# Order of the first loads, and score weights of two heads taken beside their value products, in a graph attention and message passing kernel

### What does this kernel compute?

```python
h = relu(layernorm(x))                       # x: (8, 1024, 128)
# layer 0: attention over adj, 8 heads of 128
feat = (h @ fc_w + fc_b)                     # per head (1024, 128)
q, k = feat @ q_w + q_b, feat @ k_w + k_b
a = softmax(leaky_relu(q + k.T + (1 - adj) * NEG, 0.01))
x = x + sigmoid(concat_heads(a @ feat) @ fp_w + fp_b + h)
# layer 1: convolution of 17 taps, a Gaussian kernel times messages, a GRU cell
h = relu(layernorm(x))
x_conv = relu(bn(conv1d(relu(bn(conv1d(h, 1 tap))), 17 taps)) + h)
x_nmp  = exp(-dist(h @ w_se.T)) @ relu(h @ w_msg.T + b_msg)
x = x + gru([x_conv, x_nmp], h)
```

### What was edited?

Behind x, SyncE's queue now carries fc_t's two halves, then the rest of fp. ScalarE's queue carries, behind x's second half, the short columns and fp's first part. The buffer of fp's first part has the two columns k_w and q_w copied (by GpSimd) ahead of head 0's block and behind head 1's block, so that each of the two products of `first_value_weights` is 130 columns wide and yields a head's `w_val` and its two columns of `w_kq`; `score_weights(0)` then computes heads 2 and 3 only. `w_kq` is copied in two parts. Two small operations on the vectors k_w, q_w and their biases move from VectorE to GpSimd.

```diff
+        with nc.sbuf_tensor("fc_t", [P, H, D], F32) as fc_t, nc.sbuf_tensor("fp_kq", [P, 2 * (D + 2)], F32) as fp_kq, \
+                nc.sbuf_tensor("fp_rest", [P, H - 2, D], F32) as fp_rest:
...
-        w_first_ps = banks[:, 0, 0:2 * D]
+        w_first_ps = banks[:, 0, 0:2 * (D + 2)]
...
         def _(sp):
             load_x(sp, 0)
-            sp.dma_start(vecs[:, 0:VEC_FIRST], vecs_in[:, 0:VEC_FIRST]).then_inc(vecs_loaded[0], 16)
             sp.dma_start(half(fc_cols, 0), half(fc_t_in, 0)).then_inc(fc_loaded[0], 16)
-            sp.dma_start(fp_cols[:, 0:2 * D], fp_in[:, 0:2 * D]).then_inc(fp_loaded[0], 16)
             sp.dma_start(half(fc_cols, 1), half(fc_t_in, 1)).then_inc(fc_loaded[1], 16)
-            sp.dma_start(fp_cols[:, 2 * D:], fp_in[:, 2 * D:]).then_inc(fp_loaded[1], 16)
+            sp.dma_start(fp_rest_cols, fp_in[:, 2 * D:]).then_inc(fp_loaded[1], 16)
             sp.dma_start(vecs[:, VEC_FIRST + P:], vecs_in[:, VEC_FIRST:]).then_inc(vecs_loaded[1], 16)
...
             pool.wait_ge(consts_ready, 2)
+            pool.wait_ge(vecs_loaded[0], 16)
+            pool.tensor_copy(fp_kq[:, 0:2], vec("kq_w")).then_inc(kq_beside_fp, 1)
+            pool.tensor_copy(fp_kq[:, 2 + 2 * D:], vec("kq_w")).then_inc(kq_beside_fp, 1)
+            pool.tensor_scalar(kq_sum_rep[:, :], ones[:, :], vec("kq_w")[:, 0:1], vec("kq_w")[:, 1:2], ALU.mult, ALU.add)\
+                .then_inc(kq_sum_rep_ready, 1)
+            pool.tensor_tensor(qk_b_sum[:, :], vec("qk_b")[:, 0:1], vec("qk_b")[:, 1:2], ALU.add)\
+                .then_inc(kq_sum_rep_ready, 1)
             rstd(0, 0)
             rstd(0, 1)
-            pool.wait_ge(vecs_loaded[0], 16)
...
             def first_value_weights():
                 pe.wait_ge(fp_loaded[0], 16)
+                pe.wait_ge(kq_beside_fp, 2)
                 for h in range(2):
-                    last = pe.matmul(block(w_first_ps, h), fc_t[:, h, :], fp[:, h, :], start=True, stop=True)
+                    cols = slice(h * (D + 2), (h + 1) * (D + 2))
+                    last = pe.matmul(w_first_ps[:, cols], fc_t[:, h, :], fp_kq[:, cols], start=True, stop=True)
                 last.then_inc(w_product, 1)
...
             def score_weights(part):
                 pe.wait_ge(fc_loaded[part], 16)
-                for h in range(part * H // 2, (part + 1) * H // 2):
+                for h in range(max(part * H // 2, 2), (part + 1) * H // 2):
...
-            pe.wait_ge(w_kq_ready, 1)
+            pe.wait_ge(w_kq_ready, 2)
...
             load_x(act, 1)
+            act.dma_start(vecs[:, 0:VEC_FIRST], vecs_in[:, 0:VEC_FIRST]).then_inc(vecs_loaded[0], 16)
+            act.dma_start(fp_kq[:, 2:2 + 2 * D], fp_in[:, 0:2 * D]).then_inc(fp_loaded[0], 16)
...
             act.wait_ge(w_product, 1)
-            copy(w_val[:, 0:2, :].rearrange("p h d -> p (h d)"), w_first_ps).then_inc(w_val_ready, 1)
+            copy(w_val[:, 0:2, :].rearrange("p h d -> p (h d)"), w_first_ps[:, 2:2 + 2 * D]).then_inc(w_val_ready, 1)
+            w_kq_by_head = w_kq.rearrange("p (i h) -> p h i", i=2)
+            beside = bank_pair(0)[:, 0:4 * (D + 1)].rearrange("p (h c) -> p h c", h=2)[:, :, 0:2]
+            copy(w_kq_by_head[:, 0:2, :], beside).then_inc(w_kq_ready, 1)
             act.wait_ge(h0_turned, 2)
             act.activation(half(h0_t, 1), half(slot_b, 1), ACT.Relu).then_inc(h0_t_ready[1], 1)
             act.wait_ge(kq_product, 2)
-            copy(w_kq.rearrange("p (i h) -> p h i", i=2), w_kq_ps[:, :, 0:2]).then_inc(w_kq_ready, 1)
+            copy(w_kq_by_head[:, 2:H, :], w_kq_ps[:, 2:H, 0:2]).then_inc(w_kq_ready, 1)
...
             centre(0)
             centre(1)
-            dve.wait_ge(consts_ready, 1)
-            dve.wait_ge(vecs_loaded[0], 16)
-            dve.tensor_scalar(kq_sum_rep[:, :], ones[:, :], vec("kq_w")[:, 0:1], vec("kq_w")[:, 1:2], ALU.mult, ALU.add)\
-               .then_inc(kq_sum_rep_ready, 1)
-            dve.tensor_tensor(qk_b_sum[:, :], vec("qk_b")[:, 0:1], vec("qk_b")[:, 1:2], ALU.add)\
-               .then_inc(kq_sum_rep_ready, 1)
             moments(0, x_in, 0)
```

More of the change, by code:

```diff
@@ L146, in build @@
         b_gate = sb("b_gate", [P, 3])
-        with nc.sbuf_tensor("fc_t", [P, H, D], F32) as fc_t, nc.sbuf_tensor("fp", [P, H, D], F32) as fp:
+        with nc.sbuf_tensor("fc_t", [P, H, D], F32) as fc_t, nc.sbuf_tensor("fp_kq", [P, 2 * (D + 2)], F32) as fp_kq, \
+                nc.sbuf_tensor("fp_rest", [P, H - 2, D], F32) as fp_rest:
             pass
@@ L261, in build @@
         x_summed, ln_shift_ready = sem("x_summed"), sem("ln_shift_ready")
-        w_product, bout_product = sem("w_product"), sem("bout_product")
+        w_product, bout_product, kq_beside_fp = sem("w_product"), sem("bout_product"), sem("kq_beside_fp")
         kq_product, bias_product = sem("kq_product"), sem("bias_product")
@@ L352, in load_x @@
             eng.dma_start(x_in[:, span, :], x[:, span, :]).then_inc(x_loaded[part], 16)
+        fc_cols, fp_rest_cols = (buf.rearrange("p h d -> p (h d)") for buf in (fc_t, fp_rest))
         @blk.sync
@@ L356, in _ @@
             load_x(sp, 0)
-            sp.dma_start(vecs[:, 0:VEC_FIRST], vecs_in[:, 0:VEC_FIRST]).then_inc(vecs_loaded[0], 16)
-            fc_cols, fp_cols = (buf.rearrange("p h d -> p (h d)") for buf in (fc_t, fp))
             sp.dma_start(half(fc_cols, 0), half(fc_t_in, 0)).then_inc(fc_loaded[0], 16)
-            sp.dma_start(fp_cols[:, 0:2 * D], fp_in[:, 0:2 * D]).then_inc(fp_loaded[0], 16)
             sp.dma_start(half(fc_cols, 1), half(fc_t_in, 1)).then_inc(fc_loaded[1], 16)
-            sp.dma_start(fp_cols[:, 2 * D:], fp_in[:, 2 * D:]).then_inc(fp_loaded[1], 16)
+            sp.dma_start(fp_rest_cols, fp_in[:, 2 * D:]).then_inc(fp_loaded[1], 16)
             sp.dma_start(vecs[:, VEC_FIRST + P:], vecs_in[:, VEC_FIRST:]).then_inc(vecs_loaded[1], 16)
@@ L455, in other_value_weights @@
                 for h in range(first, end):
-                    last = pe.matmul(w_rest_ps[h // 6][:, (h - 2) % 4 * D:((h - 2) % 4 + 1) * D], fc_t[:, h, :], fp[:, h, :],
+                    last = pe.matmul(w_rest_ps[h // 6][:, (h - 2) % 4 * D:((h - 2) % 4 + 1) * D], fc_t[:, h, :], fp_rest[:, h - 2, :],
                                      start=True, stop=True)
@@ L1034, in sum_output_bias @@
                     dve.wait_ge(fp_acc_ready, h + 1)
-                    dve.scalar_tensor_tensor(out=fp_acc, in0=fp[:, h, :], scalar=vec("fcb")[:, h:h + 1], in1=fp_acc,
+                    dve.scalar_tensor_tensor(out=fp_acc, in0=fp_kq[:, 2 + h * D:2 + (h + 1) * D] if h < 2 else fp_rest[:, h - 2, :], scalar=vec("fcb")[:, h:h + 1], in1=fp_acc,
                                              op0=ALU.mult, op1=ALU.add).then_inc(fp_acc_ready, 1)
```

### What did one profiled run look like?

How to read it: one execution, slowest core, us unless ns; L and a number is a source line. 1 busy time by engine, 2 the same in 40 slices (tenths; PEclk the granted TensorE clock), 3 DMA queues, 4 the chain that set the end, 5 groups by cost and what they waited for, 6 DMA issues and landing times.

```text
span 198.8 us, 3857 instructions; the slowest of 8 cores (197.7 to 198.8 us)
## 1 busy us (share of the span) xinstructions
PE 193.1 (97%) x1549; PEld 186.1 (94%) x1549; DVE 171.2 (86%) x340; ACT 70.3 (35%) x161; POOL 10.2 (5%) x19
## 2 busy tenths in 40 slices
PE   7899999999999999999999999999999999999992
PEld 7889999999999999999999999999999999887891
DVE  0947999999999999999998697766889799999584
ACT  2509470400400404330130040004655994963441
POOL 1050000200000000000000050002020000000000
PEclk9999999999999999999999999999999999999998
DMA  5999398020301102003000000000211010000003
GB/s 145 246 321 346 142 294 295 7 109 0 105 3 57 49 3 102 7 0 105 5 0 0 3 0 0 3 0 0 32 17 22 11 20 12 3 0 0 0 0 106
DMA packets 8304, 12.78 MB, mean 64 GB/s; under 512 B 5152, under 2 KB 5984, under 8 KB 7648
## 3 DMA queue, kind: packets, MB, share of 16 engines
q1 hardware_dynamic: 8064, 12.26, 20.0%
q10 hardware_dynamic: 224, 0.30, 0.4%
HBM read 11.47 MB, written 0.56 MB: 60 GB/s over the span
## 4 chain that ended last, share of the span: by engine, by line
PE 93%; DMA 3%; SPq 1%; DVE 1%; ACT 0%; issue 0%
PE banks L576 58%; PE banks L624 9%; PE banks L676 6%; PE banks L694 4%; DMA fc_t<-in_fc_t 3%; PE banks L738 2%; PE banks L665 2%; PE banks L483 1%; PE banks L484 1%; PE banks L485 1%; PE banks L462 1%; PE banks L492 1%; PE banks L601 1%; PE banks L470 1%; PE banks L594 1%; PE banks L456 1%
## 5 line engine op out<-in xcount | busy, mean ns | idle before, releaser
L576 PE MATMUL banks<-values,ring 128*128 128x129 f32 x1024 | 116.4, 275 | 0.0
L576 PEld LDWEIGHTS banks<-values,ring 128*128 128x128 f32 x1024 | 115.3, 192 | 0.2 <-issue 0.2
L1071 DVE SCALAR_TENSOR_TENSOR ring<-r_row,p_col,adj_t 128x1024 f32<-128x1024 f32 (+2 forms) x72 | 70.9, 1042 | 6.3 <-PE banks L576 6.0
L801 ACT ACTIVATE values<-banks,v_scale 128x128 f32<-128x128 f32 x48 | 13.0, 381 | 31.3 <-PE banks L485 31.3
L1091 DVE SCALAR_TENSOR_TENSOR y<-banks,rden,y 128x128 f32<-128x128 f32 x64 | 17.5, 343 | 0.4
L744 ACT ACTIVATE values<-v_col 128x8 f32<-128x8 f32 x8 | 1.4, 211 | 32.4 <-PE banks L485 32.4
L1192 DVE TENSOR_TENSOR ring<-ring,adj_t 128x1024 f32<-128x1024 f32 x8 | 9.7, 1218 | 0.5 <-ACT ring L928 0.5
L744 ACT ACTIVATE kern_hi_tiles<-ring 128x1024 fp32r<-128x1024 f32 x8 | 8.5, 1058 | 4.3 <-DVE ring L1192 4.2
L1201 DVE TENSOR_TENSOR kern_lo_tiles<-ring,kern_hi_tiles 128x1024 fp32r<-128x1024 f32 x8 | 9.7, 1219 | 0.0
L624 PE MATMUL banks<-conv_hi 128*128 128x256 f32 (+1 forms) x34 | 8.4, 285 | 0.0
L624 PE MATMUL banks<-conv_hi,conv_lo 128*128 128x256 f32 (+1 forms) x34 | 8.3, 281 | 0.0
(11 more groups left out here) (222 smaller groups left out, 266.6 us busy)
## 6 DMA issues: line engine op xcount, KB each, us to landing
adj_t<-in_adj_t SPq DMA_DIRECT2D x4, 1024.0 KB, 14.1
r_row<-r_rows SPq DMA_DIRECT2D x7, 512.0 KB, 3.6
layer<-in_raw SPq DMA_DIRECT2D x1, 1472.0 KB, 9.7
fc_t<-in_fc_t SPq DMA_DIRECT2D x2, 256.0 KB, 5.8
out_t<-ring SPq DMA_DIRECT2D x4, 128.0 KB, 2.0
fp<-in_fp SPq DMA_DIRECT2D x1, 384.0 KB, 7.2
late<-in_late SPq DMA_DIRECT2D x1, 368.0 KB, 10.1
ring<-x_blocks SPq DMA_DIRECT2D x16, 20.0 KB, 1.9
```

The costliest lines, as they stand in the source:

```text
L576: last = pe.matmul(o_block(j, i), block(scores, first + i), values[h % 4][:, t, :], start=(t == 0 and i % 3 == 0), stop=(t == T - 1), skip ...
L801: act.activation(values[h % 4][:, t, 0:D], slot_b[:, (2 * i + h % 2) * D:(2 * i + h % 2 + 1) * D], ACT.Copy, scale=v_scale[:, t, h:h + 1]) ...
L1071: dve.scalar_tensor_tensor(out=scores, in0=rows, scalar=p_col[:, t, h:h + 1], in1=edges, op0=ALU.max, op1=ALU.mult).then_inc(tile_filled, 1)
```

### What were the times without the change?

| | |
|---|---|
| time, median of 3 runs | 201.15 us (200.87 to 203.79) |
| the profiled execution | 200.58 us |
| its span, slowest of 8 cores | 198.8 us (197.7 to 198.8) |
| TensorE matmul busy | 193.1 us (97%) |
| VectorE busy | 171.2 us (86%) |
| ScalarE busy | 70.3 us (35%) |
| GpSimd busy | 10.2 us (5%) |
| chain that ended last | PE 93%, DMA 3%, SyncE's queue 1%, DVE 1% |

### What was predicted before the run?

The prediction took the landing of fc_t's second half, then TensorE's own order, to bound the start; scores at 10.2 instead of 10.71 us would take 0.5 us off 201.15 us, giving 200.6 us, between 199.9 and 201.5 us.

### Did it help?

Change in run time: +1.3%.

| | before | changed |
|---|---|---|
| time, median (runs) | 201.17 us (6) | 204.53 us (6), 203.27 to 205.02 |
| profiled execution | 200.58 us | 204.59 us |
| spans of the 8 cores in it | 197.7 to 198.8 us | 198.3 to 202.8 us |
| ratio to before | | 1.0133, 95% interval 1.0072 to 1.0193 |

The kernel became slower by 1.3%, with an interval that leaves out 1; the forecast of 200.6 us with a range up to 201.5 us missed. Ratios leave out an execution in which one die was slower than the other at a lower clock, or which took over 1.5% more than the fastest execution of its kernel; medians take in every execution.

What follows compares the result with a forecast made beforehand.

Steps and rivals of the forecast that it cites:

- the wait for fc_t's second half: Ahead of the scores: TensorE idle 0.50 us until the load lands at 9.27 us; score weights, copy and scores hang on it.
- this half, issued 0.94 us sooner: First loads: fc_t's second half issued at about 1.7 instead of 2.64 us, landing 0.5 to 1.0 us sooner.
- the same bytes have to pass first: First loads: DMA engines 0.91 to 0.97 busy, so the landing gains only 0.5 to 1.0 us where both queues share them.
- TensorE's own order: After h0's last turn at 8.8 us: four heads of score weights end at 9.9 us, scores start at 10.2, not 10.71.
- The way to a longer time that was named: First loads: x shares engines, lands after 4.9 us, h0 and turns move back about 0.5 us; kernel takes 201.6 us.
- the moved small work, the extra copy and the 130-column products: Ahead of the scores: DVE's 0.49 us to idle GpSimd, ScalarE's 0.2 us copy ends early, TensorE drops about 0.5 us.

Runs made afterwards that it cites:

- the first four experiments: Changed kernel with all loads as before (1.0022); new loads alone in the kernel before (1.0151); changed with TensorE fed (1.0106); changed with fp's first part back (1.0010).

### Why was the prediction wrong?

The main cause of the slowdown is the new order of the first loads. With the short columns and fp's first part both on ScalarE's queue behind x, fp's first part lands 6.7 to 8.2 us after its issue (at 9.3 us on the median core, where it was there at 7.6 us before), and on some cores x lands late too (VectorE starts on it at up to 6.5 us). TensorE stands still for such a load for about 2 us, and on some cores its granted clock then falls to 0.50 for some microseconds. The time is that of the slowest core. In the profiled execution that core had waited 1.86 us for fp, and the second slowest 2.17 us for x; in the other five, each with one to four cores of a low clock, the loads were not traced. With the old order of loads under the new computation the ratio to before was 1.0022 (0.9988 to 1.0057); with the new order alone in the kernel before it was 1.0151 (1.0095 to 1.0207), at least as much as the whole change (1.0133). Taking either load off ScalarE's queue removes the loss: 201.25 us with fp's first part moved back, 200.88 us with the short columns moved back, against 204.53 us.

The clock appears to be the larger part. Here are the executions behind the ratios, of eight cores each ("low" is a mean clock below 0.993, a line drawn for this table):

| kernel | executions | with a low core | longest core, median | longest core that is not low, median |
|---|---|---|---|---|
| before (beside the first four experiments) | 18 | 3 | 199.35 us | 199.2 us |
| changed | 6 | 6 | 202.75 us | 199.5 us |
| changed, all loads as before | 8 | 5 | 200.35 us | 199.05 us |
| new loads alone | 4 | 4 | 202.4 us | 199.65 us |
| changed, TensorE fed during the waits | 4 | 1 | 201.45 us | 200.5 us |
| fp's first part moved back | 10 | 5 | 199.5 us | 198.9 us |
| short columns moved back | 10 | 2 | 199.1 us | 198.95 us |

Two more executions with all loads as before, left out of its ratio, had low cores of 202.8 and 203.4 us.

In the changed kernel 15 of 48 cores are low, with a median span of 201.9 us, and the other 33 have 199.0 us. Of the 3.4 us that the longest core gained, 3.25 us lie between low cores and the rest; that difference holds the waits of these cores as well as their clock. In the profiled run, core 7 (202.8 us, clock 0.980) needed 12.11 us from the landing of fp to its attention, core 4 (199.2 us, clock 1.000), with the same work and a wait of 1.79 us, 9.03 us. TensorE fed with spare matmuls during the waits had 1 low core of 32, although fp was as late in its profiled execution; the time, 203.17 us, with the added matmuls and two long cores, does not by itself settle how much that gives back. The Trainium skill ("TensorE: Matmul & The Clock Gate", "What's actually happening") describes a clock of two levels that is at the lower one when the engine has been idle; the trace of the slowest core agrees, with 1.00 ahead of the gap and 0.50 behind it.

The steps of the prediction:

- That the change acts ahead of the scores, and that the wait for fc_t's second half ended last there: right for the kernel before. After the change no core of the profiled run waited for fc_t's second half.
- That this half, issued 0.94 us sooner, would land 0.5 to 1.0 us sooner, at 8.3 to 8.8 us, and the rest follow: this step failed twice. It landed at 7.9 to 9.7 us, 8.9 us on the median core, against 8.4 to 9.5 us and 9.0 us before; on the slowest core it came at 9.7 us. The reason given, that the same bytes have to pass first, was applied to this load alone. fp's first part, issued 0.45 us sooner, was given no landing time of its own; it landed later, at 8.4 to 9.9 us, where it was there by 8.4 us at the latest before, and this is what the slowest core waited for. What seems to count is how many packets stand ahead on its own queue. The traces show the queues taking turns packet by packet: 87 and 86 packets in one microsecond, with 0.16 MB for SyncE's and 0.01 MB for ScalarE's, which was in the short columns. That this alternation is why the short columns delay fp is worked out from those counts and from the run that moved them (fp's first part landed 5.25 us after its issue at the median, instead of 7.6 us); the size of their packets was not varied. The Trainium skill ("DMA: Bandwidth & Descriptors", "Queues, rings and completion order") says that each DMA engine goes round the queues that have work packet by packet, a packet there being a group of descriptors; the near-equal counts agree with turns dealt out evenly and do not show how large a turn is.
- That TensorE's own order is the next bound, with scores at 10.2 us: the runs do not bear it out. Even in the fastest variant, with the short columns back on SyncE's queue, the scores start at 10.6 us on the median core, as before (10.6 us), and the ratio is 0.9981 with an interval that holds 1. There VectorE starts on x at 5.1 us on the median core, against 4.7 us before, and fc_t's first half lands at 7.7 us, against 6.5 us. So what one load gained another lost.
- The way to a longer time that was named, x landing late and all turns of h0 with it, at a price of 0.5 us, did happen on some cores: on core 3 of the changed kernel VectorE started on x at 6.51 us, and that core took 200.4 us at a clock of 0.988. But the slowest core waited for fp, and the price was too small: a delay was counted as a delay, and the clock that an idle TensorE may lose was left out. With that, 1.29 us of waiting became 4.37 us on core 7.
- That the moved small work, the extra copy and the 130-column products cost nothing to speak of: roughly held. With the old loads under the new computation the ratio is 1.0022 and its interval ends at 1.0057; with the two executions of 204.52 and 205.14 us that the ratio leaves out put in, the ratio of the means is 1.005. The extra low clocks in that kernel (7 of 10 executions, 3 of 18 before) are not explained.

### What carries over to other kernels?

Moving a small load to another queue does not make it cheap or early, and issuing a load sooner need not make it land sooner: list the landing time of every load that the first matmuls wait for, not of the one that was last before, and keep many-row, few-byte transfers out of the way of a load that is waited for while another queue runs large packets. Where TensorE is the bound, price a gap twice, as the wait and as what the granted clock costs behind it, and do it for the slowest of all cores: what befalls one core of eight in each execution is the time of the kernel.

### What did the hardware show that I had not expected?

- A gap alone does not decide about the clock. On core 4 of the changed kernel it kept 1.00 behind a wait of 1.79 us, on core 7 it fell to 0.50 behind 1.86 us. Core 0 kept it through two waits, of 1.54 and 0.94 us, and with the old loads a core lost it behind 1.10 us (scores 3.57 us). What decides is open. Even before, 3 of 18 executions had a low core.
- The cores of one execution differ by microseconds in when the same load lands: x's first half was used from 3.96 us on one core and from 6.51 us on another of the changed kernel. With both loads on ScalarE's queue the latest core started at 6.5 to 6.7 us, except with TensorE fed (5.5 us); with one or both put back, at 5.6 us at the latest.
- Holding back 4.5 MB of later loads brought fp's first part forward by only about 1 us at the median (6.65 us instead of 7.6 us), less than taking away 14 KB ahead of it (5.25 us).
